# Window attention block: the third block of the MLP part's turn issued twelve matmuls later

## The edit

`turn` gets the list of blocks that it shall do, and waits for the normalised tokens only with the first of them. In a chunk, blocks 0 and 1 of the next chunk's turn stay where they were, behind block 7 of `lin2`; block 2 comes behind block 8 of `lin2`, which is twelve matmuls. The first chunk's own turn, ahead of the loop, stays whole.

```diff
-        def turn(c, p):
+        def turn(c, p, ks):
 
-            pe.wait_ge(s_xhat, c + 1)
-            for k in range(KB):
+            if ks[0] == 0:
+                pe.wait_ge(s_xhat, c + 1)
+            for k in ks:
                 bank = pX[:, (7 * p + CT + k) % 2]
                 if k == 2:
                     pe.wait_ge(s_hf, KB * c + 1)
                 for j in range(CT):
                     mm = pe.transpose(...)
                 mm.then_inc(s_tp, 1)
...
             lin2(c, range(2, 8))
             if end < 2:
-                turn(c + 1, 1 - p)
-            lin2(c, range(8, FB))
+                turn(c + 1, 1 - p, range(2))
+            lin2(c, range(8, 9))
+            if end < 2:
+                turn(c + 1, 1 - p, range(2, KB))
+            lin2(c, range(9, FB))
...
-        turn(0, 0)
+        turn(0, 0, range(KB))
```

## The program it belongs to

```python
h = layernorm(x, n1_w, n1_b)
win, pad_hw = window_partition(h, 14)
# q, k, v; softmax(q k^T * scale + rel_h + rel_w) v for each window and head
...
x = shortcut + window_unpartition(out @ proj_w + proj_b, ...)
h2 = layernorm(x, n2_w, n2_b)
mlp = gelu(h2 @ lin1_w + lin1_b, approximate=False) @ lin2_w + lin2_b   # 384 -> 1536 -> 384
return x + mlp
```

## Where the time went without the edit

| what | value |
|---|---|
| median of 3 runs | 2270.99 us |
| lowest, highest | 2264.22, 2281.66 us |
| the profiled execution's own time | 2274.24 us |
| its span in the profile | 2272.3 us |
| mean granted TensorE clock | 0.963 |
| PE busy | 2067.4 us (91%) |
| DVE, ACT, POOL busy | 1135.3, 753.3, 619.5 us |
| `lin2` matmuls (L1167) | 2304, 408.7 us |
| `lin1` matmuls (L1154) | 1728, 396.8 us |

### One profiled run, no edit

How to read it: one execution, slowest core, us unless ns; L and a number is a source line. 1 busy time by engine, 2 the same in 40 slices (tenths; PEclk the granted TensorE clock), 3 DMA queues, 4 the chain that set the end, 5 groups by cost and what they waited for, 6 DMA issues and landing times. The chain is left out here.

```text
span 2272.3 us, 35343 instructions
## 1 busy us (share of the span) xinstructions
PE 2067.4 (91%) x13536; PEld 1738.8 (77%) x13536; DVE 1135.3 (50%) x2326; ACT 753.3 (33%) x1637; POOL 619.5 (27%) x965
## 2 busy tenths in 40 slices
PE   3799889989999999988998559999999999999999
PEld 2577667767777777767776449999999999999998
DVE  5364454554554645635544255545555555555553
ACT  4244435444454544443543221111111111111111
POOL 1433433434334343443333121111111111111110
PEclk9899989989999999998998669999999999999999
DMA  2665655756657666575565251111111111111000
GB/s 82 129 129 128 146 124 129 161 115 140 145 129 158 153 144 153 130 156 115 126 156 124 66 181 42 42 42 42 42 39 34 36 38 36 38 42 42 28 28 28
DMA packets 150988, 216.80 MB, mean 95 GB/s; under 512 B 79544, under 2 KB 110756, under 8 KB 150857
## 3 DMA queue, kind: packets, MB, share of 16 engines
q1 hardware_dynamic: 100728, 132.69, 22.0%
q0 software_dynamic: 50128, 82.34, 17.3%
HBM read 69.64 MB, written 46.79 MB: 51 GB/s over the span
## 5 line engine op out<-in xcount | busy, mean ns | idle before, releaser
L1167 PE MATMUL pY<-W,Hd 128*128 128x384 f32 x2304 | 408.7, 335 | 0.0
L1167 PEld LDWEIGHTS pY<-W,Hd 128*128 128x128 f32 x2304 | 399.9, 188 | 1.2
L1154 PE MATMUL pH<-h2T,W 128*128 128x512 f32 x1728 | 396.8, 391 | 3.7 <-DVE h2T L1259 3.7
L1154 PEld LDWEIGHTS pH<-h2T,W 128*128 128x128 f32 x1728 | 325.5, 189 | 71.2 <-issue 4.1
L237 PE MATMUL pa<-hT,Wqkv 128*128 128x512 f32 x1296 | 360.2, 406 | 2.1 <-DVE hT L654 1.6
L714 DVE TENSOR_REDUCE Mx<-ps 98x2 f32<-98x392 f32 (+2 forms) x576 | 277.1, 522 | 155.5 <-PE ps L302 126.5
L237 PEld LDWEIGHTS pa<-hT,Wqkv 128*128 128x128 f32 x1296 | 226.2, 192 | 41.7 <-issue 5.4
L1203 ACT ACTIVATE GH<-pH,lb 128x512 f32<-128x512 f32 x192 | 132.2, 689 | 374.5 <-PE pH L1154 368.0
L346 PE MATMUL pt<-Xs,Ks 128*98 128x196 f32 (+2 forms) x1920 | 245.8, 273 | 1.3 <-DMA Xs<-M 1.3
L346 PEld LDWEIGHTS pt<-Xs,Ks 128*98 128x98 f32 (+2 forms) x1920 | 209.8, 176 | 32.0 <-ACT P L532 17.1
L532 ACT ACTIVATE P<-pt 98x392 f32<-98x392 f32 x384 | 169.7, 491 | 165.8 <-PE pt L346 164.2
(11 more groups left out here) (123 smaller groups left out, 2430.0 us busy)
## 6 DMA issues: line engine op xcount, KB each, us to landing
Xs<-Q SPq DMA_DIRECT2D x96, 256.0 KB, 6.4
Ks<-K POOLq DMA_DIRECT2D x96, 256.0 KB, 5.0
Xs<-RT SPq DMA_DIRECT2D x96, 224.0 KB
positions_windows<-TS SPq DMA_DIRECT2D x96, 165.4 KB
Ks<-K POOLq DMA_DIRECT2D x96, 128.0 KB, 6.3
AOn<-AOraw POOLq DMA_DIRECT2D x96, 128.0 KB, 6.3
R<-sums POOLq DMA_DIRECT2D x24, 512.0 KB, 8.7
heads_out<-AOn SPq DMA_DIRECT2D x24, 512.0 KB, 5.8
```

Of the source, the lines that this page charges most:

```text
L1154: mm = pe.matmul(pH[:, m % 2], W1[:, a, k, 128 * m:128 * m + 128], hT[:, b, k], start=(k == 0 and (a, b) == (0, 0)), stop=(k == KB - 1 and ...
L1167: mm = pe.matmul(pY[:, j, 0:DIM], Hd[:, a, m, 128 * j:128 * j + 128], W2[:, b, m], start=(m == 0 and (a, b) == (0, 0)), stop=(m == FB - 1 ...
```

## Measured

Faster: a run takes 0.52% less time than it did.

| | before | with the change |
|---|---|---|
| median of 22 runs | 2271.59 us | 2259.4 us |
| lowest, highest | 2247.79, 2307.1 us | 2235.27, 2282.55 us |
| ratio, 95% interval | | 0.9948 [0.9923, 0.9973] |
| the profiled execution's own time, its span | 2274.24, 2272.3 us | 2235.27, 2233.4 us |
| mean granted clock of it | 0.963 | 0.974 |

By the ratio the kernel is 0.52% faster, about 11.8 us (6.1 to 17.5 us, the interval times 2271.59). The ratio takes only the executions within 1.5% of the fastest of their own kernel (18 and 17 of 22), so it differs a little from that of the two medians, 0.9946. The profiled execution with the change happens to be the fastest of its 22, and it is 38.9 us shorter in span, so the two spans must not be subtracted. The program has to be cut at the first matmul of `lin1`.

The account below looks back on a forecast made before the run. The prediction took TensorE to bound the MLP part. Removing 15 waits, 7.4 us in all, from 2271.0 us gave near 2263.6 us; it predicted 2263.5 us, between 2256 and 2272.

Parts of the forecast that it names:

- The bound: MLP part: TensorE bounds the kernel, its matmuls busy 57.49 of 58 us, other engines half or less.
- half a microsecond: Each MLP chunk: about all that can be won, since TensorE's matmuls are busy 57.49 of 58 us.
- The term that was mis-sized: Next chunk's turn: TensorE idles 0.51 us before the third block, 15 times, 7.4 us in all; wait should disappear.
- The third block's delay: Next chunk's turn: third block about 1.6 us later, about 3.5 us of slack before the first linear layer.
- The way to the other side: Every chunk: two extra changes between transposes and matmuls cost TensorE 1 us, less 0.5 won; 15 chunks end near 2279 us.

Follow-up runs that it names:

- second pair of traces: Kernel before and changed kernel, both unaltered, each traced once more: 2265.92 and 2250.39 us; chunks again 57.80 and 57.11 us.

## Looking back

### Why the prediction was right, with a wait that was priced too low

The prediction was that TensorE stands still once a chunk, between the second and the third block of transposes, because the third needs the PSUM bank of the first and ScalarE has to scale that one out of it; that twelve matmuls put into this gap hide the wait; and that 7.4 us are won, to 2263.5 us. The time came to 2259.4 us, ratio 0.9948 [0.9923, 0.9973]. The range that was given, 2256 to 2272 us, also holds the kernel before (2271.59 us), so the time alone says little for the mechanism. The length of a chunk in the traces does.

**The cause.** The main cause of the gain is that this wait is gone. With the change, a chunk (one pass of the MLP loop over 512 tokens) of the MLP part takes 57.11 us instead of 57.80. When the order was left alone and only the wait was taken away, by a free bank for the third block, it took 57.09 us; with both, 57.11 us. When the third block had to wait for the scale of the second block instead of the first, so that TensorE stood idle 0.67 us longer, it took 58.46 us. The gain is that of the missing wait, and where the block stands gives nothing of its own.

**What bounds the part.** The prediction read from 57.49 us of busy matmuls in 58 us that TensorE bounds the chunk and that only the rest can be won. The bound was right: the 0.67 us of further waiting made the chunk 0.66 us longer, and with the change TensorE is busy for all 799.59 us of 14 chunks. The "half a microsecond" was not. The other engines were said to be busy for half of the 58 us or less; VectorE's 29.86 us is 51%, which changes nothing here.

**The term that was mis-sized.** The wait was entered with its idle time, 0.51 us a chunk and 7.4 us in all. By the kernel with a bank of its own for the third block, it costs 0.71 us. Of this the change gives back 0.69 us, or 10.4 us in 15 chunks, which is 0.46% of the time. The row of idle time starts at the modelled end of the last transpose before the wait. A transpose is 0.27 us long, but without a wait the next starts 0.10 us behind it (eight in 0.79 us). The 0.17 us in which it would have been overlapped counts as busy, and is lost too: 0.51 + 0.17 = 0.68 us, near the 0.71 measured. The busy times bear this out: for the same 4202 matmuls and transposes in 14 chunks TensorE was busy for 802.10 us before and for 799.59 us with the change, 0.18 us a chunk less. The weight loads beside it, which run ahead in the same stream, had the better number in their own row, 0.75 us idle before the third block. With the wait for the second block's scale the two rows read 1.18 and 1.42 us, and the measured loss was 58.46 - 57.09 = 1.37 us: one too low by 0.19 us, the other too high by 0.05. The Trainium skill says in "TensorE: Matmul & The Clock Gate", section "Step-by-step: what each phase is for", that the drain of one matmul overlaps the fill of the next, and that an isolated one can't hide its drain. The traces agree, with 0.27 us of length, as the profile models it, at 0.10 us of spacing.

**The rest of the measured gain.** The ratio gives 11.8 us (6.1 to 17.5), the MLP part 10.4 us (10.1 us in a second pair of traces, from 923.8 and 913.7 us). The 1.4 us between them lies well within the interval, and no run says where they come from. The spans of the first two traces differ by 38.9 us, of which 28.5 us lie in the attention part, at a granted clock of 0.94 and 0.96. That stretch ran from 1320.8 to 1357.4 us over seven traces of code that is the same there; why it varies stays open.

**The third block's delay.** The third block was said to come 1.6 us later, which would leave 3.5 us before the first linear layer needs it. From the first transpose of the turn to the end of the last split it was 4.81 us and is 5.58 us, only 0.77 us more, since before, the third scale had also stood 0.61 us waiting for VectorE's split of an earlier block. The split ends at 1775.24 us and the layer starts at 1779.34 us: 4.1 us of slack. The conclusion, that no new wait arises, held.

**The way to the other side.** It was that two more switches between transposes and matmuls cost TensorE up to 1 us a chunk. They cost about 0.03 us: with the bank of its own in both, 57.114 us a chunk behind the twelve matmuls against 57.087 us in the old order.

### What to carry to other kernels

Where one engine bounds a regular loop, a short wait in it for a buffer is worth at least its idle time, and either independent work put into the gap or another buffer removes it; here both gave the same 0.7 us a chunk. Price such a wait on TensorE from start to start against the same instructions without it, or bracket it by the idle times of the two rows: for both waits measured here the matmul row was too low (by 0.20 and 0.19 us) and the weight-load row slightly too high (by 0.04 and 0.05 us). For a gain of half a per cent, compare the period of the loop in the traces, which repeated to 0.01 us here as a mean of 14 chunks, rather than two spans.

### What the runs showed of the hardware that was not expected

Switching TensorE between plain transposes of 128 x 128 and matmuls of 128 x 384 is nearly free here: two extra switches, 0.03 us a chunk. The stretch up to the first `lin1`, nearly all attention, varied by 36.6 us over seven executions (1320.8 to 1357.4 us), while the MLP part, at a granted clock of 1.00, repeated within 1.1 us for the same kernel.
